# Two last linear layers of a graph network, spread over both halves of TensorE's array

## The chip, the cores and the metric

The kernel runs on one core of a Trainium2 chip. The metric is the time of one execution on the device in microseconds (us). Five engines work side by side and meet through semaphores: TensorE (PE, with its weight loads as PEld), VectorE (DVE), ScalarE (ACT), GpSimd (POOL), and SyncE (SP), which here only issues DMAs. TensorE multiplies a stationary operand, loaded first (LDWEIGHTS), with a moving operand that streams past it (MATMUL), and writes to PSUM; all the others compute from SBUF or PSUM.

## What is computed

A graph of N = 3125 nodes with 64 features and 53125 edges passes two layers; the change touches only the last two lines of the second one:

```python
def _L1_gnn_ref(x, edge_index, edge_attr, We, be, W1, b1, W2, b2):
    row, col = (edge_index[0], edge_index[1])
    edge_embedding = edge_attr @ We.T + be
    messages = jax.nn.relu(x[row] + edge_embedding)
    aggregated = jax.ops.segment_sum(messages, col, num_segments=x.shape[0])
    h = (1.0 + eps) * x + aggregated
    h = jax.nn.relu(h @ W1.T + b1)
    return h @ W2.T + b2
...
h = jnp.maximum(_layernorm(x, axis=-1), 0.0)
x = x + _L0_gnn_ref(h, edge_index, ...)        # attention over the edges, then a feed-forward block
h = jnp.maximum(_layernorm(x, axis=-1), 0.0)
x = x + _L1_gnn_ref(h, edge_index, edge_attr_32, ...)
```

## The kernel before

**Stages.** After a start (weights loaded, two norms, q, k and v of all nodes) the attention layer runs over 416 tiles of 128 edges, in groups of four; then come small node-wise layers; then the second layer over the same tiles; and at the end the two linear layers that the change touches. Everything is fp32 there. The kernel writes out each engine's program by hand, one block of code per engine, and the order in it is the order in which the engine works.

**Nodes in blocks.** Node number is p * 25 + t, with p in 0..124 and t in 0..24. The nodes are worked on by values of t, four at a time: `TBLOCKS` has seven blocks, numbers 0 to 6, of 4, 4, 4, 1, 4, 4 and 4 values of t. `JOBS`, `ORDER` and `NUMBERS` give every block of every node-wise layer a running number; the number picks one of eight PSUM banks (`bank_of`), and says which of ACT (A) or DVE (V) empties it. TensorE counts `bank_filled` up once per block, ACT and DVE count `emptied_act` and `emptied_dve`.

**The aggregate** `acc` holds the features of all nodes as columns. Tiles with even number in a group add into its partitions 0 to 63, odd ones into 64 to 127 (L1517), so the sum of both halves is wanted. The layer named `z1` (L883) gets it for nothing: its weights W1 stand twice in `w1T_sb`, one below the other, and it contracts over all 128 partitions. Its moving operand takes, for each t of the block, the 125 columns p * 25 + t: every 25th fp32 column of `acc`. Its output is 64 partitions by up to 500 columns. ACT empties blocks 0, 2, 4 and 6 (L1159), DVE blocks 1, 3 and 5 (L1567), with bias and relu, into `mT` (named columns in the profile), 64 partitions high.

**The layer named `out`** is made by `by_columns` (L622): for each t the stationary operand is the 64 x 125 piece of `mT`, the moving one is W2, 64 x 64. DVE adds the result to the residual (L1406, `add_banks`), and SP stores each block when it is added. The same function with the same shapes makes the layer `attn` after the attention.

**Two records for one product.** Each fp32 product stands in the trace as two LDWEIGHTS and two MATMUL records. So `z1` has 7 products and 14 MATMUL records, and `out` has 25 products and 50 records.

**At the start** POOL issues the weight loads (L496), clears `acc` with two memsets (L517, L519), waits for all weights, and adds a bias to the residual (L525). TensorE's first transposes (L612), too, wait for all weights; the count of those loads is `WEIGHT_DMAS`.

Of the kernel before, what the change touches and what calls it, by code (L numbers as in the profile page):

```python
# [22 lines left out]
ALU = mybir.AluOpType  # L23
ACT = mybir.ActivationFunctionType
# [3 lines left out]
N, D, H, FF, EC = 3125, 64, 4, 256, 32  # L28
# [21 lines left out]
EPS = 1e-5  # L50
DEN_EPS = 1e-16

WARM_UPS = {"xnT": 2, "last sums": 1, "den": 1, "recT": 1, "xn2T": 2, "last sums 1": 1, "z1": 1}
assert TILES % G == 0 and GROUPS % RING == 0 and NP * NT == N and RING == 2 * BATCH and G == POOLED + 1

# [40 lines left out]
def jobs_of(name, half, engine="AV"):  # L96

    return [(k, job[1:]) for k, job in enumerate(JOBS[name]) if job[0] == half and NUMBERS[name, k][3] in engine]


def last_of(name, half):
# [50 lines left out]
def build(nc, x, srcg, dstT, dstrow, eaT, wqkv, wo, ff1w, ff1b, ff2w, weT, w1T, w2T, cols, rows,  # L152
          q_table, kv_table, h_table, rel_table, out):
    with ExitStack() as ctx:
        def sb(name, shape, dt=F32):
            return ctx.enter_context(nc.sbuf_tensor(name, shape, dt))
# [19 lines left out]
        ff2w_sb = sb("ff2w_sb", [P, 2, D])  # L176
        weT_sb = sb("weT_sb", [P, G * D])
        w1T_sb = sb("w1T_sb", [2 * D, D])
        w2T_sb = sb("w2T_sb", [D, D])
        cols_sb = sb("cols_sb", [D, 5])  # L180
        ff1b_sb = sb("ff1b_sb", [P, 2])
        rows_sb = sb("rows_sb", [P, 2, D])
        be_sb = sb("be_sb", [P, D])
# [32 lines left out]
        columns = sb("columns", [P, 2 * NT * P])  # L216
        xnT = columns[0:D, 0:N]
        mT = columns[0:D, NT * P:NT * P + N]
        acc = sb("acc", [P, N + G * P])
        shift_i = sb("shift_i", [1, GROUPS, G], I32)  # L220
        set_scratch = sb("set_scratch", [P, 1])
# [267 lines left out]
        def _(pool):  # L489
# [5 lines left out]
            def load(dst, src):  # L495
                pool.dma_start(dst, src).then_inc(weights_landed, 16)  # L496

            load(cols_sb[:, :], cols[:, :])
            load(wqkv_sb[:, :], wqkv[:, :])
            load(wo_sb[:, :], wo[:, :])  # L500
            load(ff1w_sb[:, :], ff1w[:, :])
# [7 lines left out]
                load(weT_sb[j * EC:(j + 1) * EC, c * D:(c + 1) * D], weT[0:EC, :])  # L509
            for half in range(2):  # L510
                load(w1T_sb[half * D:(half + 1) * D, :], w1T[:, :])
            load(w2T_sb[:, :], w2T[:, :])

# [63 lines left out]
        def _(pe):  # L579
# [18 lines left out]
            def bank_of(name, k):  # L598

                n = NUMBERS[name, k][0]  # L600
                if n >= len(banks):
                    emptied(BY_NUMBER[n - len(banks)])
                return banks[n % len(banks)]
# [12 lines left out]
            def by_columns(name, half, source, made_by, weights_sb, width):  # L616

                for k, (ts,) in jobs_of(name, half):
                    bank = bank_of(name, k)
                    columns_made(made_by, ts)  # L620
                    for i, t in enumerate(ts):
                        last = nc.tensor.matmul(bank[0:NP, i * width:(i + 1) * width],  # L622
                                                source[:, t * NP:(t + 1) * NP], weights_sb[:, :],
                                                start=True, stop=True)
                    last.then_inc(bank_filled, 1)
# [251 lines left out]

            keep_warm(WARM_UPS["z1"])
            pe.wait_ge(added1, G * GROUPS)
            for half in range(2):  # L880
                for k, (ts,) in jobs_of("z1", half):
                    bank = bank_of("z1", k)
                    nc.tensor.matmul(bank[0:D, 0:len(ts) * NP], w1T_sb[:, :],  # L883
                                     acc[:, 0:N].rearrange("d (p t) -> d t p", t=NT)[:, ts.start:ts.stop, :],
                                     start=True, stop=True).then_inc(bank_filled, 1)
            for half in range(2):
                by_columns("out", half, mT, "z1", w2T_sb, D)


        @block.scalar  # L890
        def _(act):
# [18 lines left out]
            def filled(name, k):  # L910
                n = NUMBERS[name, k][0]
                act.wait_ge(bank_filled, n + 1)
                return banks[n % len(banks)]
# [241 lines left out]

            for half in range(2):
                for k, (ts,) in jobs_of("z1", half, "A"):
                    bank = filled("z1", k)
                    nc.scalar.activation(mT[:, ts.start * NP:ts.stop * NP], bank[0:D, 0:len(ts) * NP], ACT.Relu,  # L1159
                                         bias=cols_sb[:, 4:5]).then_inc(emptied_act, 1)  # L1160


        @block.vector
        def _(dve):
# [235 lines left out]
            def add_banks(name, within, result, other):  # L1400

                for k, (half, ts) in enumerate(JOBS[name]):
                    if not (ts.start >= within.start and ts.stop <= within.stop):
                        continue
                    bank = filled(name, k)
                    nc.vector.tensor_tensor(sbuf_nodes(result, ts),  # L1406
                                            bank[0:NP, 0:len(ts) * D].rearrange("p (t d) -> p t d", d=D),
                                            sbuf_nodes(other, ts), ALU.add).then_inc(emptied_dve, 1)
# [154 lines left out]

            for half in range(2):
                for k, (ts,) in jobs_of("z1", half, "V"):
                    bank = filled("z1", k)
                    nc.vector.tensor_scalar(mT[:, ts.start * NP:ts.stop * NP], bank[0:D, 0:len(ts) * NP],  # L1567
                                            cols_sb[:, 4:5], 0.0, ALU.add, ALU.max).then_inc(emptied_dve, 1)
            dve.wait_ge(b2_added, 1)
            for half in range(2):  # L1570
                add_banks("out", HALVES[half], h_sb, x_sb)


WEIGHT_DMAS = 11 + G


# ---- launch: one core; the host only lays the inputs out
# [47 lines left out]
```

## Time and profile before

| | us |
|---|---|
| median of 3 runs | 957.67 |
| lowest and highest | 957.35, 958.9 |
| the profiled execution, its own time | 961.05 |
| its span, first to last instruction | 959.2 |

| engine | busy us | share of the span |
|---|---|---|
| PE | 875.9 | 91% |
| PEld | 778.9 | 81% |
| DVE | 783.7 | 82% |
| POOL | 655.3 | 68% |
| ACT | 534.1 | 56% |

The shares are means over the whole span. The change touches the last 25 us and the first 20 us, so those stretches are read by themselves. A record's own duration includes the way through the engine, so a series is paced faster than its records last; the chain counts each record only up to the next, and its pieces divided by their records give the pace. In the answers on one line, three durations are the shortest, the median and the longest in ns. The ff1 product has 64 x 128 weights and 64 x 500 moving, ff2 128 x 125 weights and 128 x 64 moving, qkv 64 x 125 weights and 64 x 192 moving, all fp32 and side by side in memory. The granted clock of TensorE is told as a share of full speed: 1.00 is 2.4 GHz, 0.50 is 1.2 GHz.

### The profile page before, as it was taken

How to read it: one execution, taken by the hardware profiler on the slowest of the kernel's cores; microseconds unless marked ns; L12 is line 12 of the kernel's file. 1: busy time of each engine (PE TensorE's matmuls, PEld its weight loads, DVE VectorE, ACT ScalarE, POOL GpSimd, SP SyncE). 2: the span in 40 equal slices, each digit the busy share in tenths (PEclk: the TensorE clock that was granted, in tenths of full speed). 3: DMA queues.
4: the chain of work that ended last, by engine and by line, in shares of the span. 5: the costliest groups of instructions: out<-in, count | busy, mean ns of one | idle time of the engine just before them, and what ended most of it. 6: DMA issues, size and time to landing. Idle time of an engine off the chain costs nothing.

```text
span 959.2 us, 31372 instructions
## 1 busy us (share of the span) xinstructions
PE 875.9 (91%) x8553; PEld 778.9 (81%) x8554; DVE 783.7 (82%) x2588; ACT 534.1 (56%) x1415; POOL 655.3 (68%) x679
## 2 busy tenths in 40 slices
PE   3659999999999999999999299999999999999988
PEld 2548999999999999999777288888777787777764
DVE  8457988889898888888666789999999999998861
ACT  4225655656565556565424566666666665666651
POOL 9177777777777777777520477777777777777750
PEclk9559999999999999999979599999999999999997
DMA  5544555554555555454200122222222222222211
GB/s 107 152 109 109 120 116 122 120 120 116 127 117 122 120 119 122 114 114 106 46 1 19 29 45 49 46 46 44 44 43 46 44 44 45 43 45 45 41 23 33
DMA packets 149281, 73.65 MB, mean 77 GB/s; under 512 B 109441, under 2 KB 137553, under 8 KB 149241
## 3 DMA queue, kind: packets, MB, share of 16 engines
q1 hardware_dynamic: 127961, 40.37, 19.1%
q0 software_dynamic: 21280, 32.80, 15.5%
q8 instruction: 19, 0.31, 0.1%
q14 instruction: 21, 0.17, 0.1%
HBM read 68.91 MB, written 4.14 MB: 76 GB/s over the span
## 4 chain that ended last, share of the span: by engine, by line
PE 43%; POOL 28%; issue 12%; DVE 11%; ACT 2%; DMA 2%; DVEq 1%; POOLq 1%; SPq 0%; ACTq 0%
POOL kv L531 28%; PE ps_spare L688 13%; PE ps_sum L755 7%; PE ps_edge L646 7%; DVE acc L1517 2%; PE ps_edge L843 2%; PE ps_sum L661 2%; DVE ff_space L1462 2%; PE ps_spare L717 2%; DVE columns L1462 1%; PE ps_spare L705 1%; DVEq L1508 1%; PE ps_spare L622 1%; PE ps_node L670 1%; PE ps_node L622 1%
## 5 line engine op out<-in xcount | busy, mean ns | idle before, releaser
L531 POOL DMA_INDIRECT kv<-kv_table,idx x338 | 327.2, 968 | 122.4 <-issue 94.2
L531 POOL DMA_INDIRECT kv<-h_table,idx x312 | 298.4, 956 | 125.5 <-issue 93.9
L843 PE MATMUL ps_edge<-kv_sb,ff_space 125*128 125x192 bf16 x1300 | 118.3, 249 | 17.6 <-ACT kv_sb L1104 10.7
L843 PEld LDWEIGHTS ps_edge<-kv_sb,ff_space 125*128 125x128 bf16 x1300 | 109.8, 99 | 29.0 <-issue 11.7
L1123 ACT ACTIVATE apart<-iota_w,minus_rel 128x128 bf16<-128x128 f32 x416 | 131.3, 386 | 0.0
L1517 DVE TENSOR_TENSOR acc<-acc,ps_sum 64x128 f32 x416 | 118.7, 285 | 14.7 <-PE ps_sum L867 1.3
L843 PE MATMUL ps_edge<-kv_sb,columns 125*128 125x192 bf16 x1300 | 115.9, 246 | 7.2 <-DVE columns L1462 7.2
L843 PEld LDWEIGHTS ps_edge<-kv_sb,columns 125*128 125x128 bf16 x1300 | 108.0, 98 | 17.5 <-DVE columns L1462 11.7
L1147 ACT ACTIVATE vals<-prod 128x256 f32<-128x256 f32 x104 | 43.3, 416 | 134.1 <-DVE prod L1551 134.1
L646 PE MATMUL ps_edge<-qwin,spread 128*128 128x64 f32 x832 | 106.4, 272 | 12.4 <-DMA qwin<-q_table 12.1
L646 PEld LDWEIGHTS ps_edge<-qwin,spread 128*128 128x128 f32 x832 | 102.4, 194 | 13.5 <-issue 12.6
L1307 DVE TENSOR_TENSOR collect<-ps_node,rel 128x512 f32<-128x512 f32 x104 | 70.9, 682 | 50.7 <-PE ps_spare L688 46.8
L755 PE MATMUL ps_sum<-collect,vals 128*68 128x128 f32 x832 | 109.2, 275 | 2.5 <-DVE vals L1362 2.5
L755 PEld LDWEIGHTS ps_sum<-collect,vals 128*68 128x68 f32 x832 | 97.1, 141 | 12.8 <-DVE vals L1362 5.8
L1462 DVE TENSOR_SCALAR columns<-away 125x512 bf16<-125x512 bf16 x325 | 95.1, 298 | 3.1
L1462 DVE TENSOR_SCALAR ff_space<-away 125x512 bf16<-125x512 bf16 x325 | 93.8, 297 | 3.7 <-ACT away L1093 0.8
L688 PE MATMUL ps_spare<-kv_sb,ff_space 125*128 125x192 bf16 x975 | 89.1, 249 | 6.8 <-ACT kv_sb L972 5.6
L993 ACT ACTIVATE x_space<-ps_spare,cols_sb 64x128 f32<-64x128 f32 x78 | 35.1, 450 | 99.7 <-PE ps_spare L705 92.0
L688 PEld LDWEIGHTS ps_spare<-kv_sb,ff_space 125*128 125x128 bf16 x975 | 83.1, 101 | 7.8 <-issue 5.7
L688 PE MATMUL ps_spare<-kv_sb,columns 125*128 125x192 bf16 x975 | 87.9, 247 | 0.0
L688 PEld LDWEIGHTS ps_spare<-kv_sb,columns 125*128 125x128 bf16 x975 | 82.5, 100 | 0.1
L1297 DVE TENSOR_SCALAR ff_space<-x_space 125x384 bf16<-125x384 bf16 x325 | 74.2, 261 | 7.3 <-ACT x_space L964 7.3
(243 smaller groups left out, 1450.7 us busy)
## 6 DMA issues: line engine op xcount, KB each, us to landing
drow<-rel_table SPq DMA_DIRECT2D x104, 128.0 KB
qwin<-q_table SPq DMA_DIRECT2D x416, 32.0 KB
ea<-in_eaT SPq DMA_DIRECT2D x416, 16.0 KB
kv<-kv_table,idx POOLq DMA_INDIRECT x338
kv<-h_table,idx POOLq DMA_INDIRECT x312
idx<-in_srcg SPq DMA_DIRECT2D x208, 2.0 KB
out<-h_sb SPq DMA_DIRECT2D x6, 125.0 KB
kv_table<-kv_sb SPq DMA_DIRECT2D x1, 728.0 KB
```

Source lines behind the costliest of these rows:

```text
L531: pool.indirect_dma_start(out=kv[b][:, j, 0:width], out_offset=None, in_=table, in_offset=bass.IndirectOffsetOnAxis(ap=idx[b][:, j:j + 1], ...
L646: last = nc.tensor.matmul(ps_edge[b % 2][:, j * D:(j + 1) * D], spread[b % 2][:, j, :], qwin[b][:, j, :], start=True, stop=True)
L688: ins = nc.tensor.matmul(picked_ps, hot[b // BATCH % 2][:, t, at:at + P], h_pieces[:, t, :, :].rearrange("p k d -> p (k d)"), start=(t == ...
L755: last = nc.tensor.matmul(ps_sum[b % 2][0:VD, at], vals[b % 2][:, j, :], collect[b % 2][:, j, :], start=False, stop=j == G - 1)
L843: last = nc.tensor.matmul(bank[:, 0:PIECES3 * D], hot[b // BATCH][:, t, (b % BATCH) * P:(b % BATCH + 1) * P], h_pieces[:, t, :, :].rearran ...
L993: nc.scalar.activation(turned_sb[0:D, :], turned_ps[0:D, :], ACT.Identity, bias=cols_sb[:, 1:2], scale=cols_sb[:, 0:1]).then_inc(turned_ke ...
L1123: ins = nc.scalar.activation(apart[b % 2][:, j, :], iota_w[:, :], ACT.Abs, bias=minus_rel[:, bass.ds(group * G + j, 1)])
L1147: nc.scalar.activation(vals[b % 2][:, :, 0:D], prod[b % 2][:, :, :], ACT.Relu).then_inc(relu_made, 1)
L1297: ins = nc.vector.tensor_scalar(hot[slot][:, t, 0:len(OWN0) * P], away_own[slot], float(t), None, ALU.is_equal)
L1307: nc.vector.tensor_tensor(collect[b % 2][:, :, :], positions.unsqueeze(1).to_broadcast([P, G, P]), rel[:, bass.ds(group * G, G)].unsqueeze ...
L1462: ins = nc.vector.tensor_scalar(hot[slot][:, t, :], away_from[slot][0:NP, :], float(t), None, ALU.is_equal)
L1517: nc.vector.tensor_tensor(window, window, ps_sum[b % 2][half, j * P:(j + 1) * P], ALU.add).then_inc(added1, 1)
```

## The change

Odd blocks of `z1` are written to PSUM partitions 64 to 127 instead of 0 to 63, and emptied into partitions 64 to 127 of the columns buffer (`mT_halves`). For `out` an odd block is then contracted over partitions 64 to 127, with a second copy of W2 that stands there. Blocks are taken in pairs (0, 1), (2, 3), (4, 5), (6), and within a pair the products of the even and of the odd block alternate. Whoever empties a block of `z1`, and DVE for `out`, first waits until both blocks of the pair are filled. The bias column and W2 are loaded twice, for two more DMAs at the start.

```diff
-        w2T_sb = sb("w2T_sb", [D, D])
-        cols_sb = sb("cols_sb", [D, 5])
+        w2T_sb = sb("w2T_sb", [2 * D, D])
+        cols_wide = sb("cols_wide", [2 * D, 5])
+        cols_sb = cols_wide[0:D, :]
...
+        mT_halves = [columns[half * D:(half + 1) * D, NT * P:NT * P + N] for half in range(2)]
...
-            load(cols_sb[:, :], cols[:, :])
+            for half in range(2):
+                load(cols_wide[half * D:(half + 1) * D, :], cols[:, :])
...
-            load(w2T_sb[:, :], w2T[:, :])
+            for half in range(2):
+                load(w2T_sb[half * D:(half + 1) * D, :], w2T[:, :])
...
-            for half in range(2):
-                for k, (ts,) in jobs_of("z1", half):
-                    bank = bank_of("z1", k)
-                    nc.tensor.matmul(bank[0:D, 0:len(ts) * NP], w1T_sb[:, :],
-                                     acc[:, 0:N].rearrange("d (p t) -> d t p", t=NT)[:, ts.start:ts.stop, :],
-                                     start=True, stop=True).then_inc(bank_filled, 1)
-            for half in range(2):
-                by_columns("out", half, mT, "z1", w2T_sb, D)
+            for k, (_, ts) in enumerate(JOBS["z1"]):
+                rows = slice(k % 2 * D, (k % 2 + 1) * D)
+                nc.tensor.matmul(bank_of("z1", k)[rows, 0:len(ts) * NP], w1T_sb[:, :],
+                                 acc[:, 0:N].rearrange("d (p t) -> d t p", t=NT)[:, ts.start:ts.stop, :],
+                                 start=True, stop=True).then_inc(bank_filled, 1)
+
+            for k in range(0, len(JOBS["out"]), 2):
+                pair = pair_of("out", k)
+                halves_of = [(n, JOBS["out"][n][1], bank_of("out", n)) for n in pair]
+                for n, ts, _ in halves_of:
+                    columns_made("z1", ts)
+                longest = max(len(ts) for _, ts, _ in halves_of)
+                for step in range(longest):
+                    for n, ts, bank in halves_of:
+                        i = step - (longest - len(ts))
+                        if i < 0:
+                            continue
+                        rows = slice(n % 2 * D, (n % 2 + 1) * D)
+                        t = ts[i]
+                        last = nc.tensor.matmul(bank[0:NP, i * D:(i + 1) * D],
+                                                mT_halves[n % 2][:, t * NP:(t + 1) * NP], w2T_sb[rows, :],
+                                                start=True, stop=True)
+                        if step == longest - 1:
+                            last.then_inc(bank_filled, 1)
...
-                    bank = filled("z1", k)
-                    nc.scalar.activation(mT[:, ts.start * NP:ts.stop * NP], bank[0:D, 0:len(ts) * NP], ACT.Relu,
-                                         bias=cols_sb[:, 4:5]).then_inc(emptied_act, 1)
+                    filled("z1", pair_of("z1", k)[-1])
+                    bank, rows = filled("z1", k), slice(k % 2 * D, (k % 2 + 1) * D)
+                    nc.scalar.activation(mT_halves[k % 2][:, ts.start * NP:ts.stop * NP], bank[rows, 0:len(ts) * NP],
+                                         ACT.Relu, bias=cols_wide[rows, 4:5]).then_inc(emptied_act, 1)
...
+                    if name in PAIRED:
+                        filled(name, pair_of(name, k)[-1])
                     bank = filled(name, k)
...
-WEIGHT_DMAS = 11 + G
+WEIGHT_DMAS = 13 + G
```

DVE's side of `z1` changes as ACT's does. `pair_of(name, k)` gives the blocks of the pair, and `PAIRED` is `("out",)`.

The program of TensorE in `out`, before: ps_spare0 and ps_spare1 are the banks of blocks 0 and 1, ps_node0 and ps_node1 those of 2 and 3. One row is a run of products; the line above it is the last of `z1`.

```order
L883 MATMUL ps_sum1<-acc,w1T_sb 64x500 [waits emptied_dve,emptied_act]
L622 MATMUL ps_spare0<-w2T_sb,columns 125x64 [waits emptied_act,emptied_dve]
L622 MATMUL ps_spare0<-w2T_sb,columns 125x64 x3
L622 MATMUL ps_spare1<-w2T_sb,columns 125x64 [waits emptied_act,emptied_dve]
L622 MATMUL ps_spare1<-w2T_sb,columns 125x64 x3
L622 MATMUL ps_node0<-w2T_sb,columns 125x64 [waits emptied_act,emptied_dve]
L622 MATMUL ps_node0<-w2T_sb,columns 125x64 x3
L622 MATMUL ps_node1<-w2T_sb,columns 125x64 [waits emptied_act,emptied_dve]
```

The same place in the changed kernel:

```order
L893 MATMUL ps_sum1<-acc,w1T_sb 64x500 [waits emptied_dve,emptied_act]
L910 MATMUL ps_spare0<-w2T_sb,columns 125x64 [waits emptied_act,emptied_dve]
L910 MATMUL ps_spare1<-w2T_sb,columns 125x64
L910 MATMUL ps_spare0<-w2T_sb,columns 125x64
L910 MATMUL ps_spare1<-w2T_sb,columns 125x64
L910 MATMUL ps_spare0<-w2T_sb,columns 125x64
L910 MATMUL ps_spare1<-w2T_sb,columns 125x64
L910 MATMUL ps_spare0<-w2T_sb,columns 125x64
L910 MATMUL ps_spare1<-w2T_sb,columns 125x64
L910 MATMUL ps_node0<-w2T_sb,columns 125x64 [waits emptied_act,emptied_dve]
L910 MATMUL ps_node0<-w2T_sb,columns 125x64 x3
L910 MATMUL ps_node1<-w2T_sb,columns 125x64
```

Blocks 0 and 1 now alternate product by product. Block 3 has a single product, which stands beside the fourth of block 2. Block 6 has no partner. The order of `z1` itself is as it was.

POOL's program at the start, in the changed kernel (before, `cols` and `w2T_sb` stood there once each):

```order
L505 DMA cols_wide<-in_cols 64x5 x2
L505 DMA wqkv_wide<-in_wqkv 64x192
...
L505 DMA w1T_sb<-in_w1T 64x64 x2
L505 DMA w2T_sb<-in_w2T 64x64 x2
L528 MEMSET acc 64x3637 [waits iotas_made]
L530 MEMSET acc 4x3637 [waits acc_cleared]
L536 TENSOR_TENSOR x_sb<-x_sb,rows_sb 125x832 [waits centred,weights_landed,acc_cleared]
```

One load more stands ahead of everything in POOL's queue, and one more ahead of its memsets.

## Rows read from the trace of the kernel before

**Rows 1.** The chain that ended last, 934 to 960 us: start, us, what, records.
```profile
936.88 3.62 PE ps_node L883 x4
940.50 2.28 PE ps_edge L883 x4
...
946.39 2.23 PE ps_spare L622 x16
...
950.73 3.36 PE ps_edge L622 x16
...
955.80 0.42 DVE h_sb L1406
```

**Rows 2.** Stretches: window, length, busy of five engines (records), granted clock, DMA, GB/s.
```profile
934.82:937.50 2.68, 2.68 (x3) 0.70 (x4) 0.00 (x0) 0.58 (x1) 0.00 (x0) 0.50 0.00 0
937.50:941.00 3.50, 3.50 (x7) 0.93 (x6) 0.73 (x1) 0.55 (x2) 0.00 (x0) 0.99 0.00 0
941.00:946.30 5.30, 5.30 (x6) 0.62 (x4) 1.07 (x2) 0.88 (x2) 0.00 (x0) 1.00 0.00 0
946.30:947.80 1.50, 1.50 (x15) 1.48 (x14) 0.29 (x1) 0.67 (x1) 0.00 (x0) 1.00 0.00 0
947.80:955.80 8.00, 7.97 (x39) 7.78 (x38) 2.06 (x6) 0.00 (x0) 0.00 (x0) 0.50 0.25 74
491.60:497.20 5.60, 5.60 (x51) 5.53 (x50) 5.53 (x10) 0.24 (x1) 0.00 (x0) 1.00 0.00 0
```

**Rows 3.** The same chain at 33 us (qkv), 511 us (ff2) and 518 us (ff1).
```profile
33.43 2.56 PE ps_node L622 x8
...
511.66 3.49 PE ps_sum L802 x32
...
518.30 1.68 PE ps_edge L792 x4
```

**Rows 4.** Edge sums: chain and timeline at 300 us, timeline at 929, weight loads.
```profile
300.43 0.87 PE ps_sum L755 x8
...
300.26 1.04 PE L755 MATMUL ps_sum<-collect,vals 128*68 128x128 f32 x8
...
929.07 0.42 PEld L867 LDWEIGHTS ps_sum<-collect,vals 128*64 128x64 f32 x8 [0.81 <-ACT vals L1147]
929.07 0.66 PE L867 MATMUL ps_sum<-collect,vals 128*64 128x128 f32 x8 [0.58 <-ACT vals L1147]
...
L867 PEld LDWEIGHTS ps_sum<-collect,vals x32: 132/136/138, 921.9 to 933.0; 128*64 128x64 f32 x32
```

**Rows 5.** Timeline at 532 us, ACT and DVE: writes to every 25th column of acc.
```profile
532.16 1.08 ACT L1110 ACTIVATE acc<-ps_node 64x500 f32<-64x500 f32 x1
533.01 1.13 ACT L1110 ACTIVATE acc<-ps_edge 64x500 f32<-64x500 f32 x1
...
533.31 1.05 DVE L1489 COPY acc<-ps_node 64x500 f32<-64x500 f32 x1
```

**Rows 6.** Timeline of the start, and L525 by form: busy us, mean ns, idle.
```profile
9.04 0.56 POOL L496 DMA_DIRECT2D w2T_sb<-in_w2T  x1
9.54 3.19 POOL L517 MEMSET acc<- 64x3637 f32 x1
...
16.00 4.51 POOL L525 TENSOR_TENSOR x_sb<-x_sb,rows_sb 125x832 f32<-125x832 f32 x2
...
L525 POOL TENSOR_TENSOR x_sb<-x_sb,rows_sb 125x832 f32<-125x832 f32 x1 | 2.8, 2754 | 0.1
L525 POOL TENSOR_TENSOR x_sb<-x_sb,rows_sb 125x768 f32<-125x768 f32 x1 | 1.8, 1793 | 0.0
...
15.92 1.02 DVE L1215 SCALAR_TENSOR_TENSOR cen<-cen,stat 125x832 f32<-125x832 f32 x1
...
19.42 1.91 DVE L1215 SCALAR_TENSOR_TENSOR cen<-cen,stat 125x768 f32<-125x768 f32 x1
...
17.09 1.02 PE L612 MATMUL ps_node<-ident,cen 125*64 125x125 f32 x8 [0.79 <-DVE cen L1215]
```

More of the change, by code:

```diff
@@ L51 @@
 DEN_EPS = 1e-16
+PAIRED = ("out",)
 WARM_UPS = {"xnT": 2, "last sums": 1, "den": 1, "recT": 1, "xn2T": 2, "last sums 1": 1, "z1": 1}
@@ L98, in jobs_of, with pair_of @@
     return [(k, job[1:]) for k, job in enumerate(JOBS[name]) if job[0] == half and NUMBERS[name, k][3] in engine]
+def pair_of(name, k):
+    ks = [k - k % 2, k - k % 2 + 1]
+    return [n for n in ks if n < len(JOBS[name])]
 def last_of(name, half):
@@ L1565, in _ @@
                 for k, (ts,) in jobs_of("z1", half, "V"):
-                    bank = filled("z1", k)
-                    nc.vector.tensor_scalar(mT[:, ts.start * NP:ts.stop * NP], bank[0:D, 0:len(ts) * NP],
-                                            cols_sb[:, 4:5], 0.0, ALU.add, ALU.max).then_inc(emptied_dve, 1)
+                    filled("z1", pair_of("z1", k)[-1])
+                    bank, rows = filled("z1", k), slice(k % 2 * D, (k % 2 + 1) * D)
+                    nc.vector.tensor_scalar(mT_halves[k % 2][:, ts.start * NP:ts.stop * NP],
+                                            bank[rows, 0:len(ts) * NP], cols_wide[rows, 4:5], 0.0, ALU.add, ALU.max
+                                            ).then_inc(emptied_dve, 1)
             dve.wait_ge(b2_added, 1)
```

## The prediction

> **What bounds the kernel now.** I read the chain that ended last first. At the end it is TensorE alone: the last of z1, then the four pieces of out, one DVE addition, and the store of the last block [rows 1]. Between 934.8 and 955.8 us TensorE is busy 20.95 of 21.0 us, DVE 4.2 and ACT 2.7 (sums over the stretches) [rows 2]. After the last addition (it ends at 956.2 [rows 1]) 3.0 us of the span of 959.2 are left for the last store; that stays. So what the change takes from TensorE here comes off the time, until DVE or the stores become late.
>
> Next the pace. Four z1 records of 500 columns take 3.62 us of the chain, 0.905 each; the piece of ps_edge has two such and two of 125 columns, (2.28 - 1.81) / 2 = 0.235 for 125 [rows 1]. A record of ff1, also 500 fp32 columns but side by side in memory, takes 1.68 / 4 = 0.42 us [rows 3]. And z1 has about the same number of records per us at 1.2 GHz (up to 937.5 us) as at 2.4 GHz: its four records of 3.62 us begin at 1.2 and end at 2.4 [rows 1, 2]. So z1 is held by the read of every 25th column, at 1.8 ns per column, and neither by the array nor by its clock.
>
> In out the clock does matter. Its pace is 3.36 / 16 = 0.21 us from 950.7 us on [rows 1], where the clock is 1.2 GHz; it fell at about 947.8 us [rows 2]. ff2, with the same 125 weights and 64 columns, has 3.49 / 32 = 0.109 us [rows 3], and attn, which is out's twin, goes through its records in 5.60 / 51 = 0.11 us at 2.4 GHz [rows 2]. A contiguous column costs 0.42 / 500 = 0.84 ns, so 64 moving columns need only 0.054 us, while a load of 125 weights by the same price needs 0.105. I conclude that out is held by weight loads. That a load runs beside the matmul before it is seen in qkv at 1.2 GHz: 2.56 / 8 = 0.32 us is what its 192 columns cost at that clock (1.68 ns each), with nothing added for the 125 weights [rows 3].
>
> **z1: output in two column halves of the array.** Does the trace show two products at once? Yes, in the second layer's edge sums, which put even and odd tiles into PSUM partitions 0 to 63 and 64 to 127. In the first layer, where all go to the lower partitions, eight records of 128 columns take 1.04 us of timeline and 0.87 of chain, 0.109 each, so the last one's way out adds 0.17. In the second, eight take 0.66 us of timeline: (0.66 - 0.17) / 8 = 0.061 each [rows 4]. So two fp32 streams of contiguous columns run side by side, at nearly double pace. What no row shows is two streams that are both held by the stride. The nearest are the writes of ACT and DVE to every 25th column of acc: ACT alone takes 1.08 us for 500, and with DVE beside it 1.13, DVE 1.05 [rows 5]. Two engines on one memory don't slow each other, which speaks for a limit of each stream and not of the memory. If it is so for two streams of TensorE, the pairs (0, 1), (2, 3) and (4, 5) take 2 x 0.905 each (block 3, with 125 columns, hides beside block 2) and block 6 takes 2 x 0.905: 7.24 us instead of 12 x 0.905 + 2 x 0.235 = 11.33. That is **-4.1 us**. Bounds: 0, if the streams share the read, and -4.1.
>
> The Trainium skill ("SBUF — State Buffer", Specifications) says that SBUF needs two hits per 16-byte line for full bandwidth and that each crossing to a new line pays a penalty. Columns 100 bytes apart always cross, and the trace agrees (0.905 us against 0.42); if the penalty is the memory's and not a stream's, the sum loses its 4.1.
>
> ACT and DVE now wait for both blocks of a pair. Nobody is late by that: ACT's four take 2.7 us in all [rows 2], a pair is emptied side by side, the pair (4, 5) is filled about 5.5 us after the start of z1, and out needs it two pairs into its own work. Block 6 is emptied while pair (0, 1) of out runs.
>
> **out: contraction over two row halves.** Steps that can stand side by side: pair (0, 1) 8, pair (2, 3) 8 (six of block 2 alone, then two beside block 3), pair (4, 5) 8, block 6 8. That is 32 steps for 50 records. At 0.109 us: 3.5 us instead of 5.45, **-2.0 us**. For this two weight loads must run in the two row halves at once, and no row shows row halves. The nearest is the column-half case: its eight loads last 0.42 us together and 0.136 each, (0.42 - 0.136) / 7 = 0.04 us from one to the next, where 64 weights by 0.84 ns would need 0.054; so loads of different halves did overlap there [rows 4]. Bounds: -2.0, and 0 if loads of row halves queue; the case beyond 0 is a rival below. I take -2.0.
>
> The Trainium skill ("TensorEngine Tiling (Array Packing)", Key Properties) says that different tiles can load weights and multiply in parallel, which no row here shows for row halves. The same section says that a change of tiling mode drains the array. Before, one such change stands between z1 and out, and the chain goes from z1's last piece to out's at 946.39 [rows 1] without a gap; that step from one mode to the other stands once before and once after, and changes nothing.
>
> **The clock in out.** The granted clock was 1.2 GHz at the start of z1, 2.4 GHz from 937.5 to 947.8 us, and fell after 1.5 us of out [rows 2]. If z1 ends 4.1 us earlier, out starts at 942.2 us, and with 3.5 to 5.5 us of work it ends at about 945.9 or 947.8, so wholly at 2.4 GHz; attn is a case of 5.6 us of the same work at 2.4 GHz [rows 2]. Before, out took 955.8 - 946.3 = 9.5 us, at 2.4 GHz it would take 50 x 0.109 + 0.3 = 5.7. That is **-3.8 us** in the profiled execution. Bounds: -3.8, and 0 in an execution whose fall came later before, or comes earlier after. The timed runs lie 2.2 to 3.7 us under the profiled one (961.05), and the trace can't say whether the clock is the reason. I take three quarters of the term, -2.8, against the median.
>
> **The end.** DVE empties a pair in 2 x 0.42 us [rows 1], TensorE fills one in 0.87: DVE keeps up, with at most 0.1 us lost. The stores, 0.8 MB, now leave within some 4 us rather than 8.5; before they ran at 74 GB/s with the DMA engines a quarter busy [rows 2], so twice that rate fits. I count 0, bound +0.5.
>
> **The start.** Two loads more, each about 0.5 us of POOL (9.04 to 9.54) [rows 6], move POOL's memsets and its L525 by 1.0 us. TensorE's transposes at 17.09 wait for DVE and for the last weights. POOL began L525, which waits for the weights, at 16.00, so they were there by then; a load issued 1 us later comes by about 17.0 at the latest: hardly late. But DVE's second L1215 took 1.91 us beside L525, against 1.02 for the larger piece before, and ended at 21.33, 0.8 us after L525 (20.51): it waits for POOL. Moved by the full 1.0 us, that is +1.0 on the chain. However, L525's first half itself started beside the first L1215 (15.92 to 16.94) and was held up by it: it took 2.75 us, the other half, nearly as large, 1.79 [rows 6]. Started at 17.0 it has no such neighbour and is shorter by about 0.8. I take **+0.3**, bounds 0 and +1.0.
>
> **Sum.** -4.1 - 2.0 - 2.8 + 0.3 = -8.6 against the median of 957.67: **949.1 us**. Against the profiled execution it is -4.1 - 2.0 - 3.8 + 0.3 = -9.6, or 951.5. With the bounds of clock and start, this case reaches from -9.9 to -5.1: 947.8 to 952.6.
>
> **Rivals.**
> *Loads of the row halves queue* (no -2.0): -6.6, 951.1. For it: no row shows row halves. Against it: the column halves.
> *The strided read is shared* (no -4.1): z1 lasts as before, out starts at 946.3, and the clock falls 1.5 us into it. Then 13.5 steps at 0.109 and 18.5 at 0.210 make 5.4 us instead of 9.4: -4.0 + 0.3, 953.9. For it: the pace of z1 doesn't follow the clock, so something outside the array sets it. Against it: ACT and DVE side by side [rows 5].
> *The change doesn't do what it says*, neither half overlaps: only the start is left, +0.3 (0 to 1.0), 958.0.
> *Slower*: in out, each switch between row halves keeps a load from running beside the matmul before it. A record then costs load plus matmul, 0.105 + 0.054 = 0.16 us at 2.4 GHz and 0.32 at 1.2. If z1 gains nothing either, out takes 1.5 us for nine records and 41 x 0.32 = 13.1 for the rest, 14.6 instead of 9.4: +5.2 + 0.3, 963.2. With z1's 4.1 gained, it becomes slower only from (9.4 + 4.1) / 50 = 0.27 us per record. For it: no row alternates row halves. Against it: alternating column halves cost nothing.
>
> **How the numbers follow.** Forecast 0.48, queued loads 0.12, shared read 0.24, no overlap 0.11, slower 0.05. Forecast, queued loads and shared read lie under 957.67 by more than 0.2% (1.9 us, about what a measurement of this kernel can tell from no change); I leave 0.03 of them for a shared read in which out gains little too: faster 0.81, same 0.14, slower 0.05. The range reaches from the low bound of the forecast, with 1 us for the clock in timed runs, to the shared read with 0.7 more at the start and some 1.2 us less from the clock: 946.8 to 955.8.
>
> **What would show it.** z1 right: its records start in pairs and the stage lasts 7.2 us. Wrong: 0.905 us from start to start throughout. out right: records of two banks start together, 16 in about 0.9 us. Clock right: 1.00 in the whole of out. Start right: first L612 (now L623) within 0.3 us of 17.1, and the second L1215 (now under another number) ending by 21.7. The forecast is most wrong if the read of every 25th column is one resource for the whole of TensorE.

## The result, and the profile of the changed kernel

| | us |
|---|---|
| changed kernel, median of 9 runs | 953.64 (951.86 to 957.59) |
| kernel before, the same comparison, median of 9 | 959.88 (957.35 to 960.7) |
| ratio, 95% interval | 0.9949, 0.9931 to 0.9967 |
| profiled execution of the changed kernel, its span | 951.86, 950.0 |

It is faster by 0.5%. Against the 957.67 us of the prediction that is 952.8 (951.1 to 954.5 by the interval), 4.9 us less (3.2 to 6.6), where 8.6 were forecast. The ratio is taken over all nine executions of each kernel; the two medians alone lie 6.2 us apart, which is inside that interval. The number alone would fit the rival of the shared read (953.9) best. The trace shows that it was not that.

The chain that ended last, in the changed kernel, from the last of the edge sums on (columns as in [rows 1], which it answers):

```profile
931.32 0.30 DVE acc L1547
...
931.67 1.10 PE ps_spare L893
...
937.30 1.81 PE ps_sum L893 x2
939.12 1.02 PE ps_spare L910 x16
940.13 0.76 PE ps_node L910 x9
...
941.00 0.87 PE ps_edge L910 x15
941.87 0.89 PE ps_sum L910 x8
942.81 0.04 issue
942.86 0.42 DVE h_sb L1436
```

z1 now lasts from 931.67 to 939.05, 7.4 us instead of 11.5, and from the start of out to that of the last addition there are 3.8 us instead of 9.5: sixteen records in 1.02 us and fifteen in 0.87, where [rows 1] has sixteen in 3.36. The last block, which has no partner, needs 0.89 us for its eight. But this chain ends at 943.28, and the span at 950.0: **6.7 us** stand behind the last addition, 3.0 before. The stretches show what fills them (columns as in [rows 2]):

```profile
931.60:939.00 7.40, 7.33 (x14) 1.66 (x14) 1.86 (x4) 2.02 (x3) 0.00 (x0) 1.00 0.00 1
939.00:943.30 4.30, 3.75 (x51) 3.56 (x50) 2.49 (x7) 0.68 (x1) 0.00 (x0) 1.00 0.15 41
943.30:949.30 6.00, 0.00 (x0) 0.00 (x0) 0.00 (x0) 0.00 (x0) 0.00 (x0) 0.73 0.32 107
```

No engine works in the last of them; the stores do, and the DMA engines are busy by a share of 0.32, not 1. SP issued its seven stores between 940.7 and 944.3, as the timeline has it:

```profile
940.72 3.60 SPq L370 DMA_DIRECT2D out<-h_sb  x7
```

Nothing is issued after that, and microsecond by microsecond the share stands still, before it and after it:

```profile
943.00:944.00 1.00, 0.00 (x0) 0.00 (x0) 0.28 (x1) 0.00 (x0) 0.00 (x0) 1.00 0.33 99
944.00:945.00 1.00, 0.00 (x0) 0.00 (x0) 0.00 (x0) 0.00 (x0) 0.00 (x0) 1.00 0.33 115
945.00:946.00 1.00, 0.00 (x0) 0.00 (x0) 0.00 (x0) 0.00 (x0) 0.00 (x0) 1.00 0.36 110
...
947.00:948.00 1.00, 0.00 (x0) 0.00 (x0) 0.00 (x0) 0.00 (x0) 0.00 (x0) 0.50 0.34 121
```

I read a queue full of work at a share of a third as a third of the engines, each of them full; a1 and c1 below test that. The kernel before was nearly there already, once its stores had begun (the first line has their start):

```profile
948.00:949.00 1.00, 1.00 (x6) 1.00 (x7) 0.34 (x1) 0.00 (x0) 0.00 (x0) 0.50 0.08 20
...
948.70:951.00 2.30, 2.30 (x13) 2.30 (x12) 1.03 (x3) 0.00 (x0) 0.00 (x0) 0.50 0.28 81
951.00:953.00 2.00, 2.00 (x11) 2.00 (x11) 0.42 (x1) 0.00 (x0) 0.00 (x0) 0.50 0.31 96
```

The DMA view of both gives the work. The share of q1 times 16 engines times the length of the window is 0.222 x 16 x 12.0 = 43 engine-us before (947.2 to 959.2) and 0.226 x 16 x 11.0 = 40 after (939 to 950). The second line is of the changed kernel:

```profile
q1 hardware_dynamic: 910, 0.80, 22.2%
```
```profile
q1 hardware_dynamic: 910, 0.80, 22.6%
```

On five engines (why five is shown below) 40 engine-us are 8.0 us. The same view gives the share in 40 slices of 0.275 us, in tenths, and no slice is empty from about 941.5 to 949.4 us, some 7.9 us:

```profile
DMA  0000000005333333333333333333333333320000
```

**z1 in pairs.** The timeline of the changed kernel (start, us, engine, line, what, records; a record's length includes its way through the array):

```profile
931.67 1.10 PE L893 MATMUL ps_spare<-acc,w1T_sb 128*64 128x500 f32 x1 [0.41 <-DVE acc L1547]
...
931.77 1.07 PE L893 MATMUL ps_node<-acc,w1T_sb 128*64 128x500 f32 x1
932.59 1.09 PE L893 MATMUL ps_spare<-acc,w1T_sb 128*64 128x500 f32 x1
...
932.66 1.92 PE L893 MATMUL ps_node<-acc,w1T_sb 128*64 128x500 f32 x2
```

Block 0 (here ps_spare) and block 1 (ps_node) stand side by side, each at its old pace of 0.9 us per record.

**The start.** The same view at 17 us; [rows 6] has these before:

```profile
17.06 3.78 POOL L536 TENSOR_TENSOR x_sb<-x_sb,rows_sb 125x832 f32<-125x832 f32 x2
...
17.41 1.14 PE L623 MATMUL ps_node<-ident,cen 125*64 125x125 f32 x8 [0.58 <-DVE cen L1243]
...
19.74 1.92 DVE L1243 SCALAR_TENSOR_TENSOR cen<-cen,stat 125x768 f32<-125x768 f32 x1
```

POOL's addition begins 1.06 us later, lasts 3.78 instead of 4.51, and DVE's second piece ends at 21.66 instead of 21.33: 0.3 us. But in this execution DVE was 0.3 us late before the loads could reach it: its first L1243 begins at 16.24, where [rows 6] has 15.92. The run a1_cut, described below, has the same start as the changed kernel, and its DVE is as early as before:

```profile
15.92 1.03 DVE L1244 SCALAR_TENSOR_TENSOR cen<-cen,stat 125x832 f32<-125x832 f32 x1
...
19.65 1.91 DVE L1244 SCALAR_TENSOR_TENSOR cen<-cen,stat 125x768 f32<-125x768 f32 x1
```

There the second piece ends at 21.56: the loads alone cost 0.2 us of it.

### The profile page after: what moved, and what is told of

It reads as the page before. It is cut to its first block, busy times and chain, and to the rows that moved or that the text cites. A ratio compares the mean times of both kernels' runs of the same rounds, so it can differ in the third digit from the quotient of the medians.

```text
span 950.0 us, 31387 instructions
## 1 busy us (share of the span) xinstructions
PE 859.3 (90%) x8553; PEld 767.5 (81%) x8554; DVE 785.5 (83%) x2588; ACT 534.5 (56%) x1415; POOL 655.3 (69%) x681
## 4 chain that ended last, share of the span: by engine, by line
PE 42%; POOL 28%; issue 12%; DVE 11%; DMA 2%; ACT 2%; DVEq 1%; SPq 1%; POOLq 1%; ACTq 0%
POOL kv L542 28%; PE ps_spare L699 14%; PE ps_sum L766 8%; PE ps_edge L657 7%; DVE acc L1547 2%; PE ps_sum L672 2%; PE ps_edge L854 2%; DVE ff_space L1492 2%; PE ps_spare L728 2%; DVE columns L1492 1%; PE ps_spare L716 1%; DVEq L1538 1%; PE ps_node L681 1%; DVE columns L1424 1%; DVE prod L1581 1%
## 5 line engine op out<-in xcount | busy, mean ns | idle before, releaser
L1020 ACT ACTIVATE x_space<-ps_spare,cols_wide 64x128 f32<-64x128 f32 x78 | 35.1, 450 | 96.8 <-PE ps_spare L716 85.4
```

The source lines that it names most:

```text
L1020: nc.scalar.activation(turned_sb[0:D, :], turned_ps[0:D, :], ACT.Identity, bias=cols_sb[:, 1:2], scale=cols_sb[:, 0:1]).then_inc(turned_ke ...
```

## The experiments

Two executions of one kernel differ by several us here (25 of the kernel before, timed beside a1 to a4, lie between 953.95 and 964.64), and the profiles do so before z1: the last addition into `acc` ended between 930.4 and 936.3 us in thirteen profiles, with no order by kernel. So profiles are compared by their **tail**, from the end of that addition to the end of the span, which holds all that the change does but its start. It is 959.2 - 934.76 = 24.4 us before and 950.0 - 931.62 = 18.4 after, 6.0 less. Three pieces of it say where it goes:

| kernel | z1 | out to last addition | behind it | tail | ratio to before (95%) |
|---|---|---|---|---|---|
| before | 11.5 | 9.5 | 3.0 | 24.4 | 1 |
| changed | 7.4 | 3.8 | 6.7 | 18.4 | 0.9949 |
| a1_cut | 7.4 | 3.8 | 4.7 | 16.9 | 0.9923 (0.989, 0.9956) |
| a2_pairstore | 7.4 | 3.8 | 2.9 | 14.8 | 0.9899 (0.9848, 0.9951) |
| a3_serial_out | 7.4 | 4.0 | 6.1 | 17.9 | 0.9959 (0.9933, 0.9985) |
| a4_before_cut | 11.5 | 9.0 | 2.3 | 23.3 | 1.0004 (0.9978, 1.003) |
| b1_rows_only | 11.5 | 3.8 | 6.7 | 22.7 | 0.9964 (0.9944, 0.9985) |
| b2_loads_only | 11.5 | 7.6 | 3.3 | 23.4 | 1.0006 (0.9983, 1.003) |
| b3_act_rest | 7.4 | 3.8 | 2.9 | 14.6 | 0.9913 (0.9868, 0.9958) |
| b4_unstrided | 3.5 | 3.8 | 2.9 | 10.7 | 0.9849 (0.9814, 0.9884) |
| c1_rows124 | 7.4 | 3.8 | 9.4 | 21.1 | profile only |
| c2_rows120 | 7.4 | 4.0 | 4.0 | 16.4 | profile only |
| c3_pair_uncut | 7.4 | 3.8 | 7.4 | 19.1 | profile only |

Beside the three pieces a tail has the last addition's own 0.42 us and up to 0.5 us ahead of z1.

My theory was now that the stores take what is missing, because 125 rows are spread over 5 of the 16 DMA engines. The rivals were a rate of 110 to 120 GB/s that the memory does not exceed, a fixed latency behind the last store, and SP issuing too late.

The excerpts of code below leave out SP's last wait, whose count follows the number of stores; a line of `...` stands for lines left out.

**a1_cut: every store cut at 112 rows.**

```diff
-                by_nodes(sp, dram_nodes(out, ts), sbuf_nodes(h_sb, ts), out_stored, ts)
+                for a, b in ((0, 112), (112, NP)):
+                    sp.dma_start(dram_nodes(out, ts)[a:b], sbuf_nodes(h_sb, ts)[a:b]).then_inc(out_stored, 16)
```

> The changed kernel, each of its seven stores of 125 rows of SBUF cut in two, 112 rows and 13 (14 stores). Measured on the tail, from the end of the last addition into acc to the end of the span: 24.4 us before (934.8 to 959.2), 18.4 us after (931.6 to 950.0). Theory 'five engines': a store of 125 rows is worked by 5 of the 16 DMA engines (the DMA share after is 0.33 and never more), so seven stores need 8 us whatever TensorE does. Cut, the share goes well over 0.33; what is late next is SP, which takes about 0.45 us per store: tail 16 to 17.5 us. Rival 'memory rate': stores go at 110 to 120 GB/s because the memory takes no more; then the share may change but the GB/s don't, and the tail stays 18.4 or grows.

The share rises from 0.33 to about 0.5 and the tail falls by 1.5 us (by 2.0 behind the last addition, with 0.5 lost ahead of z1):

```profile
945.00:946.00 1.00, 0.44 (x5) 0.30 (x3) 0.85 (x3) 0.00 (x0) 0.00 (x0) 1.00 0.49 143
946.00:947.00 1.00, 0.00 (x0) 0.00 (x0) 0.00 (x0) 0.00 (x0) 0.00 (x0) 1.00 0.52 141
```

Not more, since SP needs 0.41 us for an issue: its fourteen last from 943.41 to 949.16, 3.2 us past the end of the last addition (945.97). One bound was taken away, and the next stood 2.0 us behind it.

**a2_pairstore: the same cut, one store for both blocks of a pair.** Eight issues instead of fourteen.

```diff
-            for k, (_, ts) in enumerate(TBLOCKS):
-                sp.wait_ge(emptied_dve, NUMBERS["out", k][2])
-                by_nodes(sp, dram_nodes(out, ts), sbuf_nodes(h_sb, ts), out_stored, ts)
+            for k in range(0, len(TBLOCKS), 2):
+                last = min(k + 1, len(TBLOCKS) - 1)
+                ts = range(TBLOCKS[k][1].start, TBLOCKS[last][1].stop)
+                sp.wait_ge(emptied_dve, NUMBERS["out", last][2])
+                for a, b in ((0, 112), (112, NP)):
+                    sp.dma_start(dram_nodes(out, ts)[a:b], sbuf_nodes(h_sb, ts)[a:b]).then_inc(out_stored, 16)
```

> The changed kernel, one store per pair of blocks instead of one per block, each cut into 112 and 13 rows: 8 stores. Five engines: the last addition ends at 943.3 in the profile of after, two stores of 0.45 us and 2.2 us to land: tail 14.6 us, 3.8 less than after, and a time 0.4% under the changed kernel's. Memory rate: 0.8 MB at 120 GB/s are 6.7 us from the first pair's addition on, and bigger stores begin later: tail 18.5 or more.

```profile
946.00:947.00 1.00, 0.65 (x6) 0.51 (x5) 0.88 (x3) 0.00 (x0) 0.00 (x0) 1.00 0.84 258
947.00:948.00 1.00, 0.00 (x0) 0.00 (x0) 0.18 (x1) 0.00 (x0) 0.00 (x0) 0.93 0.72 214
948.00:949.00 1.00, 0.00 (x0) 0.00 (x0) 0.00 (x0) 0.00 (x0) 0.00 (x0) 0.50 0.79 249
```

Twice the rate of the changed kernel, so the memory's rate was not the limit, and behind the last addition 2.9 us, where the kernel before has 3.0. The tail is 24.44 - 14.79 = 9.65 us shorter than before, and the sum had 4.1 + 2.0 + 3.8 = 9.9 for it in the profiled execution: with the stores out of the way the rest of the sum comes out. The timing says no more than that it can be so: the ratio is 0.9899, which on 957.67 is 948.0 us (943.1 to 953.0, from four executions), with the forecast of 949.1 inside. A fixed latency behind the last store is excluded as the cause of the 3.7 us.

**a4_before_cut: the cut of a1 in the kernel before.**

> The kernel before, with its stores cut into 112 and 13 rows. Five engines: before, the stores had 9.7 us for 8 us of work, so they were nearly a bound already; the last one, 25 rows per engine at 0.046 us, gets shorter by some 0.8 us: tail 24.4 less 0.5 to 1.2 us, where out runs at the same clock. Memory rate: no difference.

0.65 us less behind the last addition, no measurable difference in time. The tail is 1.1 us shorter, but 0.5 of that is the clock in out, which fell later here. Where TensorE fills a block every 1.7 us, the stores are hidden but for the last one. Behind the last addition the same edit is worth 0.65 us before the change and 2.0 after it.

**c1, c2, c3: which number of rows.** a2 made two edits at once. c3 has the pairs without the cut, c1 and c2 cut at 124 and at 120 rows:

```diff
-                for a, b in ((0, 112), (112, NP)):
+                for a, b in ((0, 124), (124, NP)):
```

> As the kernel with stores by pairs of blocks cut at 112 rows (its share of DMA time 0.72 to 0.84, its tail from the last addition into acc to the end of the span 14.8 us), but cut at 124 rows, with the one row left by itself. Theory, the number of DMA engines on a store is the largest whole number up to 16 that divides its rows: 125 gives 5, 112 gives 16, 124 gives 4. So one row fewer than 125 makes the stores slower: the share never over 0.25 but for the single rows, some 90 GB/s (22 for each engine, as 110 to 120 for five), 0.79 MB in 8.3 to 9 us, a tail of 19.4 to 20.2 us. Rival one, 125 is slow because it is odd or no multiple of some power of two, and any even number is good: share over 0.5, tail under 16. Rival two, the number of rows in itself decides (the store is cut into sixteenths of 128): as 125 rows, share 0.33, tail 18.2.

> The same, cut at 120 rows. By the largest divisor up to 16 this gives 15 engines: the share between 0.7 and 0.85 and the tail as with 112 rows, 14.7 to 15.1 us. By the rival that a power of two decides it gives 8 engines: the share at most 0.5 and the tail from 15.5 us on.

> Stores by pairs of blocks, four in all, but all 125 rows in each: it parts the two edits that were made together before, the pairing (fewer, larger pieces) and the cut at 112 rows. Theory, the cut does nearly all of it: five engines, share 0.33, the 0.8 MB in 7.0 to 7.3 us from 10.4 us after the last addition on, tail 17.9 to 18.4 us. Rival, the larger pieces do it (twice the bytes per packet): share still 0.33 but over 150 GB/s, tail under 17 us.

One stretch of each, 124, 120 and 125 rows:

```profile
951.00:952.00 1.00, 0.00 (x0) 0.00 (x0) 0.00 (x0) 0.00 (x0) 0.00 (x0) 0.50 0.26 102
```
```profile
943.00:944.00 1.00, 0.69 (x5) 0.51 (x3) 0.65 (x3) 0.00 (x0) 0.00 (x0) 0.54 0.86 282
```
```profile
946.00:947.00 1.00, 0.00 (x0) 0.00 (x0) 0.00 (x0) 0.00 (x0) 0.00 (x0) 0.50 0.33 107
```

With 124 rows the share stays at 0.24 to 0.27 from 947 us on and the tail is 21.1 us, 6.3 worse than with 112; with 120 rows the share goes up to 0.86. So it is not evenness and not size: 124 = 4 x 31 has 4 as its largest divisor up to 16, 125 has 5, 120 has 15, 112 has 16, and 4/16 = 0.25 and 5/16 = 0.31 are the shares seen, with up to 0.05 more; why there is more, no run shows. The Trainium skill ("DMA: Bandwidth & Descriptors", Why a DMA increments its semaphore by 16 and not by 1) has this rule: a DMA takes the largest number of engines up to 16 that divides the slowest dimension of both sides. The traces agree: the share fits 4 and 5 engines at 124 and 125 rows, and at 120 and 112 rows its 0.86 and 0.84 need at least 14 of the 16, though they do not tell 15 from 16. Pairs without the cut give 19.1 us, no better than the changed kernel: the cut does the work, the pairing only lets SP issue it in time. And c3 has four issues in place of seven, so SP issuing too late is excluded for the changed kernel. c1 and c3 missed their upper ends by 0.9 and 0.7 us, as I had taken 8.3 to 9 us of store work for 124 rows; the window gives 0.205 x 16 x 12 / 4 = 9.8, and 0.230 x 16 x 10.5 / 5 = 7.7 for c3, where I had 7.0 to 7.3. c2 missed by 1.3. Against a2 it lost 0.35 ahead of z1, 0.2 in out, where its clock fell 3.3 us in, and 1.0 behind the last addition, where one fetch of instructions stands after the stores in its DMA view. That this fetch sets the end was not tested.

**b3_act_rest: ACT issues the parts of 13 rows, SP those of 112.** These are ACT's lines; SP's are those of a2 with the first part alone.

```diff
+            for k in range(0, len(TBLOCKS), 2):
+                last = min(k + 1, len(TBLOCKS) - 1)
+                ts = range(TBLOCKS[k][1].start, TBLOCKS[last][1].stop)
+                act.wait_ge(emptied_dve, NUMBERS["out", last][2])
+                act.dma_start(dram_nodes(out, ts)[112:NP], sbuf_nodes(h_sb, ts)[112:NP]).then_inc(out_stored, 16)
```

> Stores per pair of blocks as in a2, but SP issues the pieces of 112 rows and ACT those of 13, so that neither has to issue two in a row. From the end of the last addition to the end of the span a2 took 3.0 us, with two issues of SP of about 0.45 us one after the other: here 2.5 us, tail 14.4. If the landing of the larger piece sets the end and not the second issue, the tail stays 14.8.

2.9 us behind the last addition, as a2, and not 2.5. The issue of the last small part was not what the end waited for. That it is the way of the last large one follows from the two cases that I had put, and no run shows it by itself.

**b1_rows_only: out over both row halves, z1 as before.**

```diff
-                nc.tensor.matmul(bank_of("z1", k)[rows, 0:len(ts) * NP], w1T_sb[:, :],
+                nc.tensor.matmul(bank_of("z1", k)[0:D, 0:len(ts) * NP], w1T_sb[:, :],
```

ACT and DVE read partitions 0 to 63 of every bank accordingly, still write the odd blocks to 64 to 127 of the columns buffer, and no longer wait for both blocks of a pair.

> The changed kernel, but z1 writes every block to PSUM partitions 0 to 63 as before; ACT and DVE move the odd blocks into partitions 64 to 127 of the columns buffer as they empty them, and out runs in row halves as in the changed kernel. Column halves alone are undone. z1 takes 11.4 us again instead of 7.4. Five engines (stores of 125 rows): from the first record of out to the end it takes 11.0 us as in the changed kernel, whichever clock out gets, because the stores set it: tail 22.5 to 22.9 us. If TensorE set the end, out would take 3.8 us at 2.4 GHz or up to 5.4 with a fall of the clock, and 3.0 for the last store: tail 18.4 to 20.0.

z1 takes 11.5 us again and everything behind it is the changed kernel's, to 0.01 us. The two halves of the change are independent: 22.7 - 18.4 = 4.3 us of tail for z1, 4.1 of them its own. Out's gain of 5.7 is worth only 24.4 - 22.7, or 1.8 us before rounding: the stores keep the rest.

**b2_loads_only: the two extra loads, nothing else.**

```diff
             load(cols_sb[:, :], cols[:, :])
+            load(cols_more[D:2 * D, :], cols[:, :])
...
             load(w2T_sb[:, :], w2T[:, :])
+            load(w2T_more[D:2 * D, :], w2T[:, :])
...
-WEIGHT_DMAS = 11 + G
+WEIGHT_DMAS = 13 + G
```

> The kernel before with the two loads more and nothing else (two buffers that nobody reads; all waits for the weights wait for them too). Prediction's term: +0.3 us, bounds 0 and 1.0: DVE's second scaling of the first norm ends at 21.33 in the profile of before and should end at 21.6; in the changed kernel it ended at 21.66, but there the whole of DVE's start was 0.3 later from the landing of x on. If that was chance, here it comes at 21.3 and the loads cost nothing.

1.0006 (0.9983 to 1.003): no cost that the timing can tell from none. In its trace DVE's second piece ends at 21.57, as expected (21.6), though its first piece begins 0.2 us earlier than before (15.74). It has the kernel before's program in z1 and out, yet its out took 7.6 us instead of 9.5:

```profile
945.40:949.40 4.00, 4.00 (x33) 3.50 (x33) 1.40 (x4) 0.68 (x1) 0.00 (x0) 1.00 0.09 25
949.40:953.00 3.60, 3.60 (x19) 3.60 (x19) 0.85 (x2) 0.00 (x0) 0.00 (x0) 0.50 0.34 100
```

The clock fell 3.5 us into out (its first record is at 945.89), 1.5 us in the kernel before's own profile and 1.9 in a4. So what the change gains from the clock depends on the execution: 9.5 - 5.7 = 3.8, 9.0 - 5.7 = 3.3 and 7.6 - 5.7 = 1.9 us in these three.

**a3_serial_out: both halves used, block after block, no alternation.**

```diff
-                for step in range(longest):
-                    for n, ts, bank in halves_of:
...
+            for n, (_, ts) in enumerate(JOBS["out"]):
+                bank = bank_of("out", n)
+                columns_made("z1", ts)
```

> The changed kernel, but the products of out block by block: even blocks still in the lower and odd ones in the upper 64 partitions, no alternation and no wait for the pair. TensorE needs 50 steps of 0.109 us for out instead of 32, +2.0 us. Five engines: the stores start as early as after and remain the bound, so the tail grows by 0 to 0.5 us only. If TensorE set the end, the tail would grow by 2.0 us, to 20.4.

I expected out to lose its overlap. It did not: 4.0 us instead of 3.8. Its timeline (ps_spare is block 0, then block 1; ps_node is block 2, which comes after both in the program):

```profile
944.59 0.32 PE L902 MATMUL ps_node<-w2T_sb,columns 64*125 64x64 f32 x1
...
944.69 0.27 PE L902 MATMUL ps_spare<-w2T_sb,columns 64*125 64x64 f32 x1
...
944.75 0.27 PE L902 MATMUL ps_node<-w2T_sb,columns 64*125 64x64 f32 x1
...
944.91 0.27 PE L902 MATMUL ps_spare<-w2T_sb,columns 64*125 64x64 f32 x1
```

By these starts block 2 begins while block 1 still has records to go: TensorE took products of the idle row half ahead of the queue of the other. The alternation is worth 0.15 us of out, the use of both halves, with the clock, 5.5. The Trainium skill ("TensorE: Matmul & The Clock Gate", The mechanism) states that MATMULs start and end in program order; for starts this trace differs, and the measurement decides. The tail shows no loss, as forecast, but not for the forecast's reason: the stores would have hidden a loss, and there was none to hide. The tail is even 0.5 us shorter, of which 0.6 lies behind the last addition; why, I can't say.

**b4_unstrided: a2 with contiguous columns in z1.** Its output is the wrong nodes' (it reads `acc` in its stored order), so its time is that of the read alone.

```diff
-                                 acc[:, 0:N].rearrange("d (p t) -> d t p", t=NT)[:, ts.start:ts.stop, :],
+                                 acc[:, ts.start * NP:ts.stop * NP],
```

> The kernel a2 (stores per pair, 112 and 13 rows), with z1 reading columns of acc that lie side by side instead of every 25th; the nodes then come out in a wrong order, so this measures the price of the stride alone. A limit of each stream: records of 500 columns go at 0.42 us in pairs at 2.4 GHz (0.84 at 1.2), z1 takes 3.4 us plus 0.1 instead of 7.4 where the clock is high, up to 6.8 where it is low: tail 11 to 14 us. If something else than the stride held z1 (its loads, its writes to PSUM), z1 stays near 7 us at 2.4 GHz.

```profile
936.34 0.63 PE L896 MATMUL ps_spare<-acc,w1T_sb 128*64 128x500 f32 x1 [0.41 <-DVE acc L1550]
...
936.44 0.60 PE L896 MATMUL ps_node<-acc,w1T_sb 128*64 128x500 f32 x1
936.81 0.58 PE L896 MATMUL ps_spare<-acc,w1T_sb 128*64 128x500 f32 x1
```

z1 takes 3.5 us instead of 7.4, and the tail of 10.7 lies 0.3 under the forecast's lower end. Two contiguous streams and two strided ones both run side by side without slowing each other, so the read of every 25th column limits each stream by itself, at twice its time, and 3.9 us of it are still in the kernel.

## Why the prediction was partly wrong

**The step that failed is "The end".** It counted 0, with a bound of +0.5, for the stores, because before they ran at 74 GB/s "with the DMA engines a quarter busy [rows 2], so twice that rate fits". In the profiles the stores cost 6.7 - 3.0 = **3.7 us**. The gap between the 8.6 us forecast and the 4.9 measured is as large, but its interval is 2.0 to 5.4, so that the equal number is partly luck and the size rests on the profiles. The quarter was a mean over 8 us in which little was stored at first (0.08 from 948 to 949 us) and 0.28 to 0.31 later. A ceiling of 16/16 was assumed, and for 125 rows it is 5/16 = 0.31: [rows 2] already showed four fifths of it. a2 gives the size from the other side: it takes the bound away and has 2.9 us behind the last addition. Part of this could be read beforehand: the stores of the kernel before are 43 engine-us of work, which five engines do in 8.6 us, while out was to last 3.5. That it is five engines could not be read from the share with certainty; c1 showed it.

**z1, -4.1: right.** 11.5 to 7.4 us, records in pairs. That ACT and DVE wait for a pair left no gap in TensorE's chain. The shared read, the rival that I gave 0.24, is excluded by the pairs and by b4.

**out, -2.0, and its clock, -3.8 against the profiled execution: right together.** 9.5 to 3.8 us is 5.7 of 5.8, with 1.00 through all of out. Row halves load and multiply side by side, which no row had shown: sixteen records in 1.02 us and fifteen in 0.87, where eight of a lone block take 0.89. Queued loads and the slower rival (0.32 us per record) are excluded. The clock's share against the median, -2.8, was a choice; three profiles of programs like the one before give 3.8, 3.3 and 1.9, mean 3.0. That the order must alternate for the overlap was an assumption of the change and of mine, and a3 refutes it.

**The start, +0.3: the wait was right, the size partly luck.** The changed kernel's own marks (L623 at 17.41, L1243 to 21.66 where 21.7 was the limit) hold the 0.3 us by which its DVE was late already. With DVE on time (a1_cut) the second piece ends 0.2 us later than before, which is too small for b2's timing to resolve.

**The range** (946.8 to 955.8) held the time only because it reached to the shared read, a rival that did not happen; that is luck. The case as I drew it ended at 952.6 and had no store in it; a rival "the stores become the bound" was missing, though the text names their being late as the thing to look for.

**Better than both:** a2 and b3 keep the change and cut the stores, 0.9899 and 0.9913; but their intervals overlap with that of the changed kernel, so that the gain over it is shown by the tails (3.6 and 3.8 us less) and not yet by the timing alone.

## What to carry to other kernels

Before a stage is shortened, take the work of the transfers that it hides in engine-us (share times 16 times window), divide it by the engines that such a transfer can use (here the largest divisor up to 16 of its rows), and put that beside the new length of the stage. A share of DMA time that stands still at about 0.25 or 0.33 while stores are queued was here a full set of few engines, not an idle set of many; try the number of rows (112 and 13 instead of 125). And compare executions that vary for other reasons by the stretch behind a fixed event, since the total hid here that every part of TensorE's gain had come in the profiles.

## What the runs showed that I had not expected

- One row fewer makes a store slower: once the queue is full, 124 rows run at about 100 GB/s and a share of 0.26, 125 at 96 to 128 and 0.31 to 0.36, 112 and 120 at 175 to 282 and 0.70 to 0.86.
- Products of one row half start ahead of earlier ones of the other half (a3: ps_node at 944.59, ps_spare still at 944.91).
- A moving operand of every 25th fp32 column costs 0.9 us per 500 columns and stream, contiguous 0.42, and two streams of either kind keep their pace side by side.
